# Linear attention of layer 3: features on partitions, values spread by transfers, sums as products of TensorE, tiles of 512 tokens

### Which function is being tuned?

```python
def _L3_attn_ref(q_x, ...):
    B, N, D, H = (4, 512, 128, 16)
    HD = D // H
...
    xn = _ln(q_x, ln1_w, ln1_b)
    q = (xn @ wq + bq).reshape(b, n, H, HD).transpose(0, 2, 1, 3)
    k = (xn @ wk + bk).reshape(b, n, H, HD).transpose(0, 2, 1, 3)
    v = (xn @ wv + bv).reshape(b, n, H, HD).transpose(0, 2, 1, 3)
    fq = jax.nn.elu(q) + 1.0
    fk = jax.nn.elu(k) + 1.0
    kv = jnp.einsum('bhnd,bhne->bnde', fk, v)
    qkv = jnp.einsum('bhnd,bnde->bhne', fq, kv)
    k_sum = fk.sum(axis=1)
    qk = jnp.einsum('bhnd,bnd->bhn', fq, k_sum)
    attn = qkv / (qk[..., None] + 1e-06)
    attn = attn.transpose(0, 2, 1, 3).reshape(b, n, c)
    attn = attn @ wo + bo
    x = q_x + attn
...
```

### What does the change do?

Only the linear attention phase is rewritten. Channels stay on the partitions, and the phase works on 8 tiles of 512 tokens. Q, K and V are three products of 512 columns. V is copied to SBUF with its bias by ScalarE, and eight transfers spread it: the 8 values e of a head go to each of the head's 8 partitions, as 8 planes of 512 tokens. For each of the 8 values of e VectorE multiplies a plane by the K features, TensorE sums over heads with a matrix of ones at equal d (which also leaves the sum on every head's partitions), VectorE multiplies this by the Q features, and TensorE sums over d and puts the result on the partition of e, adding into one bank. The denominator is made likewise with two products. GpSimd does nothing in the phase. The phase has no transposes; loops are unrolled; its weights and tables are loaded during the norm phase before it.

```diff
--- before.py
+++ after.py
@@ -1423,145 +1423,190 @@
             finish(NI - 1, 1)
     close(c, S, NI)
-def linear_attention_phase(c, NT):
+def linear_attention_phase(c, NT, loaded):
     nc, bank = c.nc, c.bank
...
+    F, NG, E = 512, NTOK // 512, 8
+    WQKV, WO, COLS, LIN, w_in = loaded
+    SAME_D, SAME_H, TO_E = LIN[:, 0:P], LIN[:, P:2 * P], lambda e: LIN[:, 2 * P + 7 - e:3 * P + 7 - e]
+    Q_BANK, K_BANK, V_BANK, KV_BANK, NUM_BANK, DEN_BANK, O_BANK = bank[0], bank[1], bank[2], bank[3:5], bank[5], bank[6], bank[7]
     with ExitStack() as ctx:
         sb = lambda nm, shape, dt=F32: c.sb("l" + nm, shape, dt, ctx)
...
+        V, VB = sb("V", [P, 2, F]), sb("VB", [P, 2, E, F])
+        EX, RL, FQ, FK = sb("EX", [P, 2, F]), sb("RL", [P, 2, F]), sb("FQ", [P, 2, F]), sb("FK", [P, 2, F])
+        PD, NM, DQ, RD, AT = sb("PD", [P, 4, F]), sb("NM", [P, 3, F]), sb("DQ", [P, F]), sb("RD", [P, F]), sb("AT", [P, F])
+        S = signals(c, l_q=1, l_k=1, l_v=1, l_vc=1, l_vb=16 * 8, l_ex=2, l_rl=2, l_f=2, l_pv=E, l_kv=E,
+                    l_ks=1, l_dq=1, l_den=1, l_rd=4, l_n=E, l_num=E, l_at=1, l_o=1, l_y=1, l_de=1)
+        qr, kr, vr, vc, vb, ex, rl, fr, pv, kv, ks, dq, den, rd, nr, num, at, orr, yr, de = S
         block = ctx.enter_context(nc.Block())
         @block.sync
         def _(sp):
...
+            for g in range(NG):
+                after(sp, vc, g)
+                after(sp, pv, g - 2)
+                for d in range(8):
+                    sp.dma_start(VB[d:P:8, g % 2, :, :], V[:, g % 2, :]).then_inc(vb.sem, 16)
         @block.scalar
         def _(act):
...
+            act.wait_ge(w_in, 16 * 4)
+            for g in range(NG):
+                after(act, vr, g)
+                after(act, vb, g - 2)
+                nc.scalar.activation(V[:, g % 2, :], V_BANK[:, :], ACT.Identity, bias=COLS[:, 2:3]).then_inc(vc.sem, 1)
+                for n, (ready, src) in enumerate(((kr, K_BANK), (qr, Q_BANK))):
+                    after(act, ready, g)
+                    after(act, fr, g - 1, n + 1)
+                    nc.scalar.activation(EX[:, n, :], src[:, :], ACT.Exp, bias=COLS[:, 1 - n:2 - n]).then_inc(ex.sem, 1)
+                    nc.scalar.activation(RL[:, n, :], src[:, :], ACT.Relu, bias=COLS[:, 1 - n:2 - n]).then_inc(rl.sem, 1)
         @block.tensor
         def _(pe):
...
+            pe.wait_ge(w_in, 16 * 4)
+            def project(g, ready, out, n):
+                if g >= NG:
+                    return
+                after(pe, (rl, rl, vc)[n], g - 1, (2, 1, 1)[n])
+                pe.matmul(out[:, :], WQKV[:, n * P:(n + 1) * P], NT[:, tok(g, F)], start=True, stop=True).then_inc(ready.sem, 1)
+            def spread(g, e):
+                after(pe, pv, g, e + 1)
+                if e >= 2:
+                    after(pe, nr, g, e - 1)
+                else:
+                    after(pe, nr, g - 1, e + 7)
+                pe.matmul(KV_BANK[e % 2][:, :], SAME_D, PD[:, e % 4, :], start=True, stop=True).then_inc(kv.sem, 1)
+            def gather(g, e):
+                after(pe, nr, g, e + 1)
+                if e == 0:
+                    after(pe, at, g - 1)
+                pe.matmul(NUM_BANK[:, :], TO_E(e), NM[:, e % 3, :], start=(e == 0), stop=(e == E - 1)).then_inc(num.sem, 1)
+            def finish(g):
+                after(pe, at, g)
+                after(pe, yr, g - 1)
+                pe.matmul(O_BANK[:, :], WO[:, :], AT[:, :], start=True, stop=True).then_inc(orr.sem, 1)
+            project(0, vr, V_BANK, 2)
+            project(0, kr, K_BANK, 1)
+            project(0, qr, Q_BANK, 0)
+            for g in range(NG):
+                after(pe, fr, g, 1)
+                after(pe, rd, g - 1)
+                pe.matmul(DEN_BANK[:, :], SAME_D, FK[:, g % 2, :], start=True, stop=True).then_inc(ks.sem, 1)
+                spread(g, 0)
+                project(g + 1, vr, V_BANK, 2)
+                spread(g, 1)
+                if g:
+                    finish(g - 1)
+                gather(g, 0)
+                spread(g, 2)
+                after(pe, dq, g)
+                pe.matmul(DEN_BANK[:, :], SAME_H, DQ[:, :], start=True, stop=True).then_inc(den.sem, 1)
+                gather(g, 1)
+                spread(g, 3)
+                project(g + 1, kr, K_BANK, 1)
+                gather(g, 2)
+                spread(g, 4)
+                project(g + 1, qr, Q_BANK, 0)
+                for e in range(3, E - 2):
+                    gather(g, e)
+                    spread(g, e + 2)
+                gather(g, E - 2)
+                gather(g, E - 1)
+            finish(NG - 1)
         @block.vector
         def _(v):
...
+            v.wait_ge(w_in, 16 * 4)
+            def times_k(g, e):
+                if e == 0:
+                    after(v, vb, g)
+                    after(v, fr, g, 1)
+                if e >= 4:
+                    after(v, kv, g, e - 3)
+                else:
+                    after(v, kv, g - 1, e + 5)
+                v.tensor_tensor(PD[:, e % 4, :], VB[:, g % 2, e, :], FK[:, g % 2, :], ALU.mult).then_inc(pv.sem, 1)
+            def feature(g, n):
+                if g >= NG:
+                    return
+                after(v, rl, g, n + 1)
+                if n == 0:
+                    after(v, ks, g - 2)
+                v.scalar_tensor_tensor((FK, FQ)[n][:, g % 2, :], EX[:, n, :], 1.0, RL[:, n, :], ALU.min, ALU.add).then_inc(fr.sem, 1)
+            def times_q(g, e):
+                after(v, kv, g, e + 1)
+                if e >= 3:
+                    after(v, num, g, e - 2)
+                else:
+                    after(v, num, g - 1, e + 6)
+                v.tensor_tensor(NM[:, e % 3, :], KV_BANK[e % 2][:, :], FQ[:, g % 2, :], ALU.mult).then_inc(nr.sem, 1)
+            def denominator(g, n):
+                part = slice(n * P, (n + 1) * P)
+                if n == 0:
+                    after(v, den, g)
+                    after(v, at, g - 1)
+                    v.tensor_scalar(DQ[:, :], DEN_BANK[:, :], 1e-6, None, ALU.add).then_inc(de.sem, 1)
+                    after(v, de, g)
+                v.reciprocal(RD[:, part], DQ[:, part]).then_inc(rd.sem, 1)
+            def divide(g):
+                after(v, num, g)
+                after(v, rd, g)
+                after(v, orr, g - 1)
+                v.tensor_tensor(AT[:, :], NUM_BANK[:, :], RD[:, :], ALU.mult).then_inc(at.sem, 1)
+            def update(g):
+                after(v, orr, g)
+                v.scalar_tensor_tensor(c.HT[:, tok(g, F)], O_BANK[:, :], COLS[:, 3:4], c.HT[:, tok(g, F)], ALU.add, ALU.add).then_inc(yr.sem, 1)
+            feature(0, 0)
+            feature(0, 1)
+            for g in range(NG):
+                times_k(g, 0)
+                times_k(g, 1)
+                if g:
+                    divide(g - 1)
+                after(v, ks, g)
+                after(v, fr, g, 2)
+                after(v, rd, g - 1)
+                v.tensor_tensor(DQ[:, :], DEN_BANK[:, :], FQ[:, g % 2, :], ALU.mult).then_inc(dq.sem, 1)
+                times_q(g, 0)
+                times_k(g, 2)
+                times_q(g, 1)
+                if g:
+                    update(g - 1)
+                times_k(g, 3)
+                times_q(g, 2)
+                denominator(g, 0)
+                times_k(g, 4)
+                times_q(g, 3)
+                denominator(g, 1)
+                times_k(g, 5)
+                times_q(g, 4)
+                feature(g + 1, 0)
+                times_k(g, 6)
+                times_q(g, 5)
+                denominator(g, 2)
+                times_k(g, 7)
+                times_q(g, 6)
+                feature(g + 1, 1)
+                denominator(g, 3)
+                times_q(g, 7)
+            divide(NG - 1)
+            update(NG - 1)
+    close(c, S, NG)
 def ffn(c, cfg):
@@ -2297,8 +2342,12 @@
         norm_phase(c, dict(xnorm, name="h3", layer=3, nmod=0), c.HT)
         with ExitStack() as part:
             NT = c.sb("NT3", [P, NTOK], F32, part)
-            norm_phase(c, dict(hnorm, name="i3", ngain="ln1w", nshift="ln1b"), NT)
-            linear_attention_phase(c, NT)
+            WQKV, WO = c.sb("lWQKV", [P, 3 * P], F32, part), c.sb("lWO", [P, P], F32, part)
+            COLS, LIN = c.sb("lCOLS", [P, 4], F32, part), c.sb("lLIN", [P, 3 * P + 7], F32, part)
+            lin_in = c.sem("l_w_in")
+            norm_phase(c, dict(hnorm, name="i3", ngain="ln1w", nshift="ln1b"), NT, None,
+                       [(WQKV[:, :], "wqkv3", lin_in), (WO[:, :], "wo3", lin_in), (COLS[:, :], "lcols", lin_in), (LIN[:, :], "lin", lin_in)])
+            linear_attention_phase(c, NT, (WQKV, WO, COLS, LIN, lin_in))
         ffn(c, dict(hnorm, name="f4", layer=3, gmod=2, ngain="ln2w", nshift="ln2b", NCH=4, sel=[None] * 4, glu=False,
                     fn=ACT.Gelu, w1="w1_4", w2="w2_4", hbias="hb4", ybias="yb4", plus=True))
         ffn(c, dict(xnorm, name="f3", layer=3, nmod=3, gmod=5, wr="wr3", E=8, renorm=False, NCH=11,
@@ -2346,8 +2395,8 @@
```

(26 more changed lines are left out.)

### What did one profiled run look like?

How to read it: one execution, slowest core, us unless ns; L and a number is a source line. 1 busy time by engine, 2 the same in 40 slices (tenths; PEclk the granted TensorE clock), 3 DMA queues, 4 the chain that set the end, 5 groups by cost and what they waited for, 6 DMA issues and landing times. The chain is left out here.

```text
span 3666.1 us, 70823 instructions
## 1 busy us (share of the span) xinstructions
PE 2720.9 (74%) x20756; PEld 1809.7 (49%) x20756; DVE 2283.8 (62%) x5534; ACT 1324.2 (36%) x3004; POOL 1106.0 (30%) x1121
## 2 busy tenths in 40 slices
PE   5888534228788887878488886888799944478899
PEld 3665433216566565367355554666344711155344
DVE  5776761148888785422367766775555689955455
ACT  1566201005555553323156642564322211123221
POOL 2332107733434332546422223332000244411000
PEclk9999765558999998889679996999899955589999
DMA  3332303334333320346311103331000000000000
GB/s 71 52 49 35 118 36 61 43 78 61 48 47 48 46 38 30 141 104 114 78 24 25 24 11 40 46 51 38 2 1 0 1 3 0 0 7 24 4 0 23
DMA packets 154677, 148.84 MB, mean 41 GB/s; under 512 B 29433, under 2 KB 135555, under 8 KB 149379
## 3 DMA queue, kind: packets, MB, share of 16 engines
q1 hardware_dynamic: 118882, 121.52, 17.1%
q0 software_dynamic: 34336, 21.83, 4.2%
q10 hardware_dynamic: 1152, 1.61, 0.1%
HBM read 52.70 MB, written 33.01 MB: 23 GB/s over the span
## 5 line engine op out<-in xcount | busy, mean ns | idle before, releaser
L569 ACT ACTIVATE a1PR<-bank 128x384 f32<-128x384 f32 x512 | 242.4, 492 | 149.0 <-PE bank L626 145.8
L792 DVE TENSOR_REDUCE a1NM<-bank 128x3 f32<-128x384 f32 x512 | 263.0, 548 | 28.7 <-PE bank L608 27.0
L795 DVE TENSOR_REDUCE a2NMQ<-bank 128x2 f32<-128x512 f32 x256 | 168.3, 685 | 65.5 <-PE bank L612 65.3
L959 PE MATMUL bank<-ONES 128*128 128x256 bf16 x960 | 167.9, 281 | 23.4 <-DMA f3nWR<-in_wr 3.9
L569 ACT ACTIVATE a2PR<-bank 128x512 f32<-128x512 f32 x256 | 149.7, 596 | 96.4 <-PE bank L630 94.3
L1515 POOL TENSOR_TENSOR lM<-lF,lV 128x1024 f32<-128x1024 f32 x32 | 122.2, 3818 | 166.8 <-DVE lF L1528 166.3
L792 DVE TENSOR_REDUCE a4NM<-bank 128x3 f32<-128x384 f32 x256 | 136.1, 552 | 54.8 <-PE bank L608 53.3
L792 DVE TENSOR_REDUCE a0NM<-bank 128x3 f32<-128x384 f32 x256 | 136.8, 553 | 49.4 <-PE bank L608 46.4
L624 PE MATMUL bank<-a1QH,a1KH 128*128 128x128 bf16 x512 | 116.0, 228 | 57.0 <-ACT a1PR L569 42.2
L569 ACT ACTIVATE a4PR<-bank 128x384 f32<-128x384 f32 x256 | 121.2, 489 | 93.9 <-PE bank L626 93.0
L2163 POOL DMA_INDIRECT routed<-yY,yID x80 | 123.6, 1545 | 86.5 <-DMA routed<-yY,yID 40.0
(11 more groups left out here) (676 smaller groups left out, 8708.7 us busy)
## 6 DMA issues: line engine op xcount, KB each, us to landing
yWT<-in_w SPq DMA_DIRECT2D x40, 256.0 KB, 3.0
a1QH<-a1SPL SPq DMA_DIRECT2D x96, 64.0 KB
a1KH<-a1SPL SPq DMA_DIRECT2D x96, 64.0 KB
a1QH<-a1QH SPq DMA_DIRECT2D x96, 64.0 KB
a1KH<-a1KH SPq DMA_DIRECT2D x96, 64.0 KB
rows_by_slot<-gZB SPq DMA_DIRECT2D x5, 1040.0 KB
yXG<-rows_by_slot SPq DMA_DIRECT2D x40, 130.0 KB, 3.1
sums<-rZT SPq DMA_DIRECT2D x2, 2112.0 KB
```

The source lines that it names most:

```text
L569: nc.scalar.activation(PR[:, h % 8, :], bank[2 + h % 2][:, 0:NC], ACT.Exp, scale=SCALE)\
L792: v.tensor_reduce(NM3[:, h, :], S_BANK[h % 3][:, 0:NC].rearrange("p (n k) -> p n k", n=3), AX, ALU.max, negate=True).then_inc(s_used.sem, 1)
L795: v.tensor_reduce(NMQ[:, :, h], S_BANK[h % 3][:, 0:NC].rearrange("p (n k) -> p n k", n=2), AX, ALU.max, negate=True).then_inc(s_used.sem, 1)
L959: pe.matmul(bank[7][:, 0:2 * P], spare[:, 0:P], spare[:, :], start=True, stop=True)
```

### How fast was the old version?

| what | value |
|---|---|
| time before, median of 3 runs | 3686.21 us |
| lowest and highest | 3654.16, 3691.45 us |
| the profiled execution's own time | 3667.89 us |
| its span | 3666.1 us |
| TensorE (PE) busy over the span | 2720.9 us, 74% |
| VectorE (DVE) busy over the span | 2283.8 us, 62% |
| GpSimd (POOL) busy over the span | 1106.0 us, 30% |
| first weight load of the linear phase is issued | 2931.75 us |
| first weights needed by TensorE have landed (its first product) | 2934.98 us |
| last update of HT in the linear phase ends | 3229.66 us |
| VectorE busy in 2940 to 3228 us | 274.35 of 288 us |

### Faster or slower?

Run time went down by 3.6%.

The kernel after took 3534.88 us (median of 4 runs, 3533.18 to 3562.86), the kernel before, with one run more, 3675.4 us: a ratio of 0.9638 with a 95% interval of 0.9595 to 0.968, so 3.2 to 4.1% faster.

A forecast was written before the change was run, and what follows sets the result against it. The prediction took VectorE to bound the old linear phase (298 us); the new one needs eight tiles of 21 us, 168 us, plus 13 and 5 us, 186 us. Saving 112 us gives 3575 us, range 3535 to 3620 us.

The forecast's parts named there:

- VectorE bounds the old phase: Linear phase before the change: VectorE busy for 274.35 of 288 us, TensorE at a granted clock of 0.50.
- The sum: Whole forecast: new linear phase of 186 us against 298 us before, 112 us saved from the total.
- TensorE makes 22 products of 0.86 us a tile: New linear phase, per tile of 512 tokens: 22 products of 512 columns at full clock, 18.9 us.
- VectorE needs 17.5 to 19 us a tile: New linear phase: 22 operations of 13.4 to 15.2 us plus four reciprocals of about 4 us, as much as TensorE.
- The 0.61 us taken for a close operation of 128x512: VectorE's time per operation in the new phase where operations follow closely, against 0.69 us each otherwise.
- 21 us a tile: New linear phase: TensorE and VectorE hand over every step and don't overlap fully, 168 us for eight tiles.
- its start and end together: Ends of the new linear phase: 13 us for the first tile's projection and spread, 5 us for the last tile.
- The first tile's projection and spread cost 13 us: Start of the new phase: 13 us added; later spreads, 11 us each, hidden behind the tile before.
- TensorE's full clock holds: New linear phase: TensorE busy for nine tenths keeps full clock; the first spread wait may drop it some microseconds.
- The way to a slower kernel: Linear phase: clock stays at 0.50, 37.7 us a tile, phase some 340 us, total 3728 us; slower by over 1%: 0.02.
- the start of the sum: Time of the whole kernel before from which the forecast took its saving, 3686.21 us.

### Why the prediction held in direction, what it read wrongly in the old phase, and why more was saved than forecast

The main cause first. Of the 125.8 us that the linear attention phase lost (298.8 to 173.0 us), 97.7 us were VectorE's time lost to how its operands were placed in the old kernel, and only about 28 us are what the new layout gives beyond that. With nothing changed but the two small sums over heads, KV (of K features times values) and KS (of the K features), kept in PSUM instead of SBUF, the old layout took 201.1 us for the phase, and the kernel was 0.974 [0.9714, 0.9767] of before. In the old phase GpSimd's product of 3.8 us, which reads two tiles of SBUF, stopped VectorE at its next product with two SBUF inputs until it had ended: 2.69 us instead of 0.29, 74 us over 32 tiles. With KS alone in PSUM the short product took 0.29 us, and the wait moved to the wide product behind it (4.18 us instead of 1.98), with a phase of 292.6 us. That rules out a slow operand as the cause of the wait. The Trainium skill, SBUF — State Buffer, section "Who interferes with whom", states that a VectorE instruction with two SBUF inputs contends with a GpSimd instruction that reads SBUF, and one with at most one SBUF input, outside the two-port modes, does not; by this rule both runs come out as they did, and the traces agree (2.69 and 4.18 us with two SBUF inputs, 0.29 us with one).

The other 24 us of the 97.7 are the wide product of 128x1024, which fell from 1980 to 1218 ns with KV in PSUM, while GpSimd had no part in it (1.98 us also in the last tile, with GpSimd idle). The Trainium skill, VectorE: DVE Perf Modes, section "The TRN2 errata — SBUF-src ops pay a fixed extra latency per instruction", gives (N+151)/0.96 for a float32 add of two tensors; an estimate by that page, taken over to a product, is 1224 ns for 1,024 elements. The run with KV in PSUM agrees with 1218 ns; the 1980 ns of before do not. Why KV is slower to read from SBUF was not isolated: it is a second SBUF input, repeated over the heads, and read with a step of eight elements. The first two alone don't cost this. In another phase of the kernel before, VectorE compares 128x2048 elements, both inputs in SBUF and the second repeated, in 2293 ns, for twice the elements:

```profile
L1717 DVE TENSOR_TENSOR rT<-rSFC,rM 128x2048 f32<-128x2048 f32 x1 | 2.3, 2293 | 0.0
```

The step is what is left, though no run changed it by itself.

Point by point:

- VectorE bounds the old phase, at a granted clock of 0.50 for TensorE: right, and tested. With added products that kept the clock at 0.99 the old tiles came every 9.00 us, against 8.93 us. But 274.35 us busy of 288 was read as work, and 74 us of it was standing still under GpSimd's products, of which the prediction has no word. The sum did not suffer, since it took the whole old phase as gone; that was luck, as the account of why the phase was slow was wrong.
- TensorE makes 22 products of 0.86 us a tile, 18.9 us: right. Over seven steps it was busy for 131.64 us, 18.8 us each.
- VectorE needs 17.5 to 19 us a tile, its four reciprocals 4 us of this: 17.0 us (119.03 over seven steps), a little under the lower end, the reciprocals 3.8 us (30.3 over 8). The 0.61 us taken for a close operation of 128x512 is not in the rows that it names, which show 0.69 us; in the new phase such operations do start 0.61 us apart (3028.30 and 3028.91 us).
- Two engines that hand each other every step don't overlap fully, so 21 us a tile: this is the term that was mis-sized. From the first divided tile (2958.2 us) to the last (3092.9 us) seven steps take 134.7 us, 19.2 us each. That is 0.4 us above TensorE's own 18.8 us: with four buffers of products and two banks between the engines they overlap almost fully, and a tile costs what its slower engine costs (fewer buffers were not tried). Over eight tiles this is 14 us. The phase was over-estimated by 13 us, 186 us against 173.0 us, as its start and end together cost 19 us (173.0 less 8 x 19.2) where 18 us were taken.
- The first tile's projection and spread cost 13 us, the other spreads are hidden: 14.8 us from the phase's start (2922.8 us) to VectorE's first product with spread values (2937.64 us), of which VectorE stood 7.6 us for the transfers. With the spread left out from the third tile on, the phase took 173.2 us: hidden.
- TensorE's full clock holds, with a drop in the first wait only: right. It was 0.59 in the wait (2930.0 to 2937.6 us), 0.73 in the 7.4 us behind it, and 1.00 over the seven steps. The way to a slower kernel, a clock that stays at 0.50, did not come true, and nothing but the first spread leaves TensorE idle for long.
- The time fell 40 us below the forecast, and the phase is only a third of that: 14 us (112 us forecast as saved, 125.8 us measured). In the profiled executions another 9.4 us lie outside the phase, 8.3 us ahead of it and 1.1 us behind, in code that is the same; the start of the phase moved by as much and more between other runs. 11 us are the start of the sum, which went from 3686.21 us where the kernel before came to 3675.4 us with one run more. The last 6 us are the distance of the profiled executions (134.7 us apart) from the medians (140.5 us apart). So the time reached the edge of the range more by these than by the phase. The phase explains 125.8 us, and by the interval the kernels differ by 118 to 149 us of 3675.4.

What the layout itself gives: a step of 512 tokens took 35.7 us before (8.93 x 4), 23.5 us in the old layout with both sums in PSUM (2945.9 to 3128.0 us for 31 tiles of 128, times 4), and 19.2 us after. That is 4.3 us a step, 34 us for eight; 6 us of it are lost again in a longer start and end of the phase, where the first spread is waited for. Going from 256 to 512 tokens is a small part of it: with 256 the phase took 177.5 us; 128, as in the old layout, was not run. And it is not GpSimd's idleness that carries the new layout: with 32 products of GpSimd beside it, of 2.45 us instead of 3.82, it took 182.9 us.

### What carries over to other kernels?

A VectorE instruction that takes many times longer in the steady state than in the last tile, and ends with GpSimd's, may be waiting and not working: compare its minimum and its median (here 291 and 2679 ns) before its time is called work, and try one operand in PSUM before a new layout. Two lines saved three quarters of what this rewrite saved in the phase (97.7 of 125.8 us). When sums move to TensorE and buffers are two or more deep, as here, a tile may cost little more than its slower engine's time (19.2 us against 18.8), and the first transfer counts once.

### What did the runs show of the hardware that was not expected?

- A VectorE product is counted as busy while GpSimd holds it: 2.69 us shown for 0.29 us of work, with no wait in the profile.
- Freeing the first held instruction frees nothing when the next one also reads two SBUF tiles: on average 2.3 us taken from the one and 2.1 us added to the other, 6.2 us in the phase.
- The hold works both ways: GpSimd's added products took 2.35 us, and 2.74 us where a VectorE product with two SBUF inputs was running as they started.
- A product of 128x1024 with the same access patterns took 1980 ns with its small operand in SBUF and 1218 ns with it in PSUM.
- GpSimd's product of 128x1024 took 2.45 us on average with contiguous operands, against 3.82 us in the kernel before, with operands repeated and read by steps.
